# Decay differences as one full-height matmul on rows laid out by DMA, and ScalarE's own silu, in a Mamba2 and spline-FFN layer

## The edit

The four extra rows of bf16 parts that a slot needs are no longer selected by products. GpSimd splits A_cum alone (earlier, in slot 18), and SyncE writes the parts and exp(A_cum) to DRAM and loads them back, spread over partitions: `segl` (A_cum by column as stationary rows, with -1 rows) and `segr` (0/1 rows and A_cum as moving rows), two stores and 24 + 8 loads in each iteration. A slot's difference is then one product of 512 columns. exp(A_cum) comes into `e_sb` by DMA with its rows repeated, in place of four products and a ScalarE copy in each quarter. GpSimd writes the fixed patterns of `segl` and `segr` once, in iteration 0. ScalarE applies Silu itself for the six convolution outputs, the four gates z and FFN gates 6 and 7; gates 0 to 5 stay tanh. The factors 0.5 that went with tanh are taken out, and the tails' orders change.

```diff
+SPLIT_SLOT = 18
-ACT_TAIL = [("GT", 6), ("CT", 4), ("CT", 5), ("ZT", 0), ("CT", 0), ("GT", 7), ("SQ", 0),
-            ("SQ", 1), ("CT", 1), ("BT", 0), ("ZT", 1), ("SQ", 2), ("ZT", 2),
+ACT_TAIL = [("GT", 6), ("CT", 4), ("CT", 5), ("SQ", 0), ("ZT", 0), ("GT", 7), ("CT", 0),
+            ("SQ", 1), ("BT", 0), ("ZT", 1), ("CT", 1), ("SQ", 2), ("ZT", 2),
             ("CT", 2), ("SQ", 3), ("ET", 0), ("SS", 0), ("ZT", 3), ("CT", 3), ("DD", 0)]
-DVE_TAIL = [("GM", 6), ("YS", 0), ("C", 4), ("Y", 0), ("C", 5), ("Z", 0), ("C", 0), ("Y", 1), ("GM", 7),
-            ("CB", 0), ("Y", 2), ("C", 1), ("Z", 1), ("Y", 3), ("Z", 2), ("C", 2),
-            ("Z", 3), ("C", 3), ("FIN", 0), ("XT", 0)]
+DVE_TAIL = [("GM", 6), ("YS", 0), ("Y", 0), ("Y", 1), ("GM", 7), ("CB", 0), ("Y", 2), ("Y", 3), ("FIN", 0),
+            ("XT", 0)]
...
+            def spread(s):
+                sp.wait_ge(sm["parts_ready"], s + 1)
+                sp.dma_start(a_dram[s].rearrange("(p t) -> p t", p=R3), a3[:]).then_inc(sm["st_parts"], 16)
+                sp.wait_ge(sm["exp_acum"], s + 1)
+                sp.dma_start(e_dram[s].rearrange("(p t) -> p t", p=HEADS),
+                             dl[0:HEADS, :]).then_inc(sm["st_exp"], 16)
+                sp.wait_ge(sm["st_parts"], 16 * (s + 1))
+                sp.wait_ge(sm["st_exp"], 16 * (s + 1))
+                if s:
+                    sp.wait_ge(sm["y_off"], NQ * s)
+                for n in range(8):
+                    rows = bass.AP(e_dram[s].tensor, n * ST, [[0, HDIM], [8 * ST, XB], [1, ST]])
+                    sp.dma_start(e_sb[HDIM * n:HDIM * n + HDIM, :, :], rows).then_inc(sm["ld_e"], 16)
+                if s:
+                    sp.wait_ge(sm["seg_psum"], 32 * s)
+                else:
+                    sp.wait_ge(sm["pattern"], 5)
+                for n in range(4):
+                    base, h0 = 32 * n, 16 * (n // 2) + n % 2
+                    for c in range(REP):
+                        row = HEADS * c + h0
+                        tall = bass.AP(a_dram[s].tensor, row * ST, [[2 * ST, 4], [8 * ST, 2], [1, ST]])
+                        sp.dma_start(segl[base + 4 * c:base + 4 * c + 4, n, :, :], tall).then_inc(sm["ld_rows"], 16)
+                        flat = bass.AP(a_dram[s].tensor, row * ST, [[P, NQ], [2 * ST, 8], [1, P]])
+                        m = base + 4 * REP + c
+                        sp.dma_start(segr[m:m + 1, :, :, :].rearrange("p q f (j l) -> p q (f j) l", j=4),
+                                     flat).then_inc(sm["ld_rows"], 16)
             load_x(1)
+            spread(0)
             for s in range(1, NST - 1):
                 load_x(s + 1)
+                spread(s)
                 store(s - 1)
                 load_res(s)
...
                 if k == 0:
-                    pe.wait_ge(sm["a3_ready"], r + 1)
+                    pe.wait_ge(sm["ld_rows"], 16 * N_SEG * (r + 1))
...
-                nc.tensor.matmul(bank[:, :].rearrange("p (h l) -> p h l", h=4), a3n[:, c], rep(heads, P),
-                                 start=True, stop=False, skip_group_check=True)
-                for j in range(4):
-                    h = head(g, j)
-                    last = nc.tensor.matmul(bank[:, j * P:(j + 1) * P], sel[:, h:h + 1].broadcast_to([R3, P]),
-                                            a3[:, c], start=False, stop=True, skip_group_check=True)
+                n, f = row_group(g)
+                last = nc.tensor.matmul(bank[:, :], segl[:, n, f, q * P:(q + 1) * P], segr[:, q, f, :],
+                                        start=True, stop=True)
...
-                            for j in range(XB):
-                                last = nc.tensor.matmul(pm[:, j * P:(j + 1) * P], selq[:, j * P:(j + 1) * P],
-                                                        e3[:, cols(q)], start=True, stop=True)
-                            last.then_inc(sm["e_psum"], 1)
...
+                    nc.scalar.activation(gz[:, j, :], pj[pj_bank(B, "Z", j)][:], ACT.Silu).then_inc(sm["gate_tanh"], 1)
                 elif kind in ("C", "CT"):
                     act.wait_ge(sm["tap_done"], CB * s + j + 1)
-                    slot = tanh_slot(s, B, "C", j)
-                    nc.scalar.activation(slot, acc[:, j, :], ACT.Tanh, scale=0.5).then_inc(sm["silu_tanh"], 1)
...
+                    nc.scalar.activation(u[:, j, :], acc[:, j, :], ACT.Silu).then_inc(sm["u_ready"], 1)
...
-                            nc.scalar.activation(e_sb[:].rearrange("p a b -> p (a b)"), pm[:],
-                                                 ACT.Copy).then_inc(sm["e_ready"], 1)
...
                 if not B:
                     pool.wait_ge(sm["w_trans"], len(W_GROUPS))
                     Gp.memset(xpad[:].rearrange("p a b c -> p (a b c)"), 0.0).then_inc(sm["pad_zero"], 1)
+                    pool.wait_ge(sm["in_low"], 1)
+                    pool.wait_ge(sm["out_w"], XB)
+                    pool.wait_ge(sm["ld_const"], 16 * N_CONST)
+                    st.did(Gp.memset(segl[:].rearrange("p n f t -> p (n f t)"), 0.0))
+                    st.wait()
+                    for n in range(4):
+                        rows = slice(32 * n, 32 * n + 5 * REP)
+                        Gp.memset(segl[rows, n, :, :].rearrange("p f t -> p (f t)"), -1.0).then_inc(sm["pattern"], 1)
+                        pool.wait_ge(sm["pattern"], n + 1)
...
+                    Gp.tensor_tensor(segr[:].rearrange("p q f (j l) -> p (q f) j l", j=4),
+                                     bass.AP(own, 0, [[w, P], [0, 2 * NQ], [1, 4], [0, P]]), one,
+                                     ALU.mult).then_inc(sm["pattern"], 1)
```

More of the change, by code:

```diff
@@ L112, with by_silu, freed_by @@
 BY_ACT = ("DT", "X")
+SILU_J = 6
+def by_silu(kind, j):
+    return kind == "Z" or kind == "GATE" and j >= SILU_J
+def freed_by(kind, j):
+    return "pj_act" if kind in BY_ACT else "gate_tanh" if by_silu(kind, j) else "pj_dve"
 def m_by_dve(k):
@@ L125, in pj_bank, with pj_freed @@
     return pj_index(B, kind, j) % PJ_BANKS[B]
-def pj_freed(B, upto, by_act):
-    return sum((k in BY_ACT) == by_act for k, _ in PJ[B][:upto + 1])
-N_ACT, N_DVE = pj_freed(True, NPJ - 1, True), pj_freed(True, NPJ - 1, False)
+def pj_freed(B, upto, by):
+    return sum(freed_by(k, i) == by for k, i in PJ[B][:upto + 1])
+N_ACT, N_DVE = pj_freed(True, NPJ - 1, "pj_act"), pj_freed(True, NPJ - 1, "pj_dve")
 def pj_count(s, B, kind, j):
-    by_act = kind in BY_ACT
-    return (N_ACT if by_act else N_DVE) * s + pj_freed(B, pj_index(B, kind, j), by_act)
+    by = freed_by(kind, j)
+    if by == "gate_tanh":
+        return tanh_made(s, B, kind, j)
+    return (N_ACT if by == "pj_act" else N_DVE) * s + pj_freed(B, pj_index(B, kind, j), by)
 def pj_made(s, B, kind, j):
@@ L164, in head, with row_group @@
     return 8 * (g // 2) + 2 * j + g % 2
+def row_group(g):
+    return 2 * (g // 4) + g % 2, g // 2 % 2
 def w_groups():
@@ L189, in spline_unit @@
     return slice(0, P // 2), 512 * n, min(512 * n + 512, WROW)
-N_CONST = 6 + 2 * REP
+N_CONST = 4 + 2 * REP
+N_SEG = 8 * REP
 class Steps:
@@ L236, in mamba_ffn_kernel @@
         causal = sb("causal", [P, P])
-        sel = sb("sel", [R3, HEADS], BF16)
-        selq = sb("selq", [R3, INTER], BF16)
+        own = sb("own", [P, 5 * REP - 3])
         ones = sb("ones", [P, P])
@@ L300, in mamba_ffn_kernel @@
         gm = sb("gm", [P, NQ, P])
-        e_sb = sb("e_sb", [P, XB, P])
+        segr = sb("segr", [P, NQ, 2, 4 * P], BF16)
+        segl = sb("segl", [P, 4, 2, ST], BF16)
+        e_sb = sb("e_sb", [P, XB, ST])
         xpad = sb("xpad", [P, 2, HEADS, 2 * HDIM])
@@ L328, in weight_parts @@
                 w = slice(a0, a0 + 2)
-                return wdn[:, w, :], None, ps[:, :].rearrange("p (a h) -> p a h", a=2), 0.5
+                scale = 0.5 if a0 < SILU_J else 1.0
+                return wdn[:, w, :], None, ps[:, :].rearrange("p (a h) -> p a h", a=2), scale
             o = (kind == "up") * FFN
@@ L332, in weight_parts @@
             return wgu_h[:, b0, c], wgu_l[:, b0, c], ps[:, 0:n], 1.0
+        a_dram = [nc.dram_tensor(f"a_parts{s}", [R3 * ST], BF16, kind="Internal").ap() for s in range(NST)]
+        e_dram = [nc.dram_tensor(f"e_rows{s}", [HEADS * ST], F32, kind="Internal").ap() for s in range(NST)]
         w_dram = [nc.dram_tensor(f"spline_w{i}", [P * WROW], F32, kind="Internal").ap() for i in range(3)]
@@ L350, in mamba_ffn_kernel @@
         xn_ready var_ready rstd_ready xnt_high pj_done pj_act pj_dve
-        tap_done silu_tanh u_ready gate_tanh f_used o_used
-        dt_exp dt_log ad_ready scan_done dt_ready decay_ready exp_acum a3_ready e3_ready
+        tap_done u_ready gate_tanh f_used o_used
+        dt_exp dt_log ad_ready scan_done dt_ready decay_ready exp_acum parts_ready
+        st_parts st_exp ld_rows ld_e pattern
         tt_psum tt_ready g_psum gm_ready b_psum b_ready et_psum et_ready
         xt_psum xpad_ready xdec_ready seg_psum seg_read l_ready m_dve m_pool m_used
```

(127 more changed lines are left out.)

27 lines of the change are left out of this document (5 added, 22 removed).

## The program it belongs to

```python
xn = layernorm(x)
# branch 1: Mamba2 (32 heads of 16, state 128)
gate, hBC, dt = split(xn @ in_proj_w.T, [512, 1280])
hBC = silu(causal_conv4(hBC) + conv_b)
xs, B, C = split(hBC, [512, 640])
dt = clip(softplus(dt + dt_bias), 0, 100)
A_cum = cumsum(-exp(A_log) * dt)              # within a chunk
L[l, s] = exp(A_cum[l] - A_cum[s])  for l >= s, else 0
Y_diag = ((C @ B.T) * L) @ (xs * dt)
Y_off  = (C @ state) * exp(A_cum)
y = (Y_diag + Y_off + D * xs) * silu(gate)
y = y * rsqrt(mean(y * y) + eps) * norm_w
mamba = y @ out_proj_w.T
# branch 2: FFN, its weights rebuilt from control points by a cubic spline
ffn = (silu(xn @ gate_w.T) * (xn @ up_w.T)) @ down_w.T
out = x + mamba + ffn
```

## The kernel as it stood

| what | value |
|---|---|
| median of 3 runs | 971.46 us (970.77 to 971.87) |
| the profiled execution | 969.13 us, its span 967.4 us |
| PE busy | 881.5 us (91%) |
| DVE busy | 678.2 us (70%) |
| ACT busy | 579.8 us (60%) |
| POOL busy | 430.3 us (44%) |
| granted TensorE clock, mean | 0.98 |
| a table load of ScalarE (two in an iteration, before Ln and before Exp) | 1.283 us |
| load of 256 KB by SP, issue to landing | 3.1 us |

### One profiled run, no edit

The page is one execution under the profiler, slowest core; times in us unless marked ns, Lnnn a source line. Parts: engine busy times, 40 slices in busy tenths (PEclk is TensorE's granted clock), DMA queues, the critical chain, the costliest instruction groups (busy, mean ns, idle before and its releaser), DMA issues.

```text
span 967.4 us, 16378 instructions
## 1 busy us (share of the span) xinstructions
PE 881.5 (91%) x6377; PEld 620.9 (64%) x6377; DVE 678.2 (70%) x999; ACT 579.8 (60%) x1084; POOL 430.3 (44%) x366
## 2 busy tenths in 40 slices
PE   1989989999899989999899989999989998999896
PEld 1478756676566855677566765667556675667554
DVE  6267477784878667795877848786676958678555
ACT  1474477636675385745777376754857456763682
POOL 4050663453527263272635545372632726254352
PEclk9999999999999999999999999999999999999998
DMA  4430000002000020001000020000200010000100
GB/s 143 144 140 1 22 1 2 1 0 67 1 1 1 1 66 1 1 2 54 12 2 1 1 66 1 1 1 3 65 1 1 1 45 1 1 1 1 45 1 22
DMA packets 18811, 22.34 MB, mean 23 GB/s; under 512 B 2384, under 2 KB 17840, under 8 KB 18352
## 3 DMA queue, kind: packets, MB, share of 16 engines
q1 hardware_dynamic: 18736, 21.32, 6.7%
HBM read 13.95 MB, written 7.36 MB: 22 GB/s over the span
## 4 chain that ended last, share of the span: by engine, by line
PE 68%; DVE 17%; issue 7%; ACT 5%; POOL 1%; DMA 0%; SPq 0%; DVEq 0%; ACTq 0%; POOLq 0%
PE ps L509 25%; PE ps L517 15%; PE ps L560 6%; DVE acc L1049 5%; PE ps L537 5%; PE ps L541 4%; PE ps L703 4%; DVE lm L373 2%; PE ps L469 2%; ACT lm L866 2%; PE ps L568 2%; ACT lm L868 2%; PE ps L711 2%; DVE inter L1072 1%; DVE y L1037 1%
## 5 line engine op out<-in xcount | busy, mean ns | idle before, releaser
L373 DVE TENSOR_TENSOR lm<-lm,gm 128x512 f32<-128x512 f32 x200 | 176.4, 885 | 118.7 <-ACT lm L868 118.5
L866 ACT ACTIVATE lm<-ps 128x512 f32<-128x512 f32 x256 | 151.7, 593 | 156.0 <-PE ps L541 155.2
L868 ACT ACTIVATE lm<-lm 128x512 f32<-128x512 f32 x256 | 161.6, 631 | 8.0
L1049 DVE SCALAR_TENSOR_TENSOR acc<-pre,cw,acc 128x512 f32<-128x512 f32 x144 | 151.1, 1049 | 9.3 <-ACT halo L821 9.2
L373 POOL TENSOR_TENSOR lm<-lm,gm 128x512 f32<-128x512 f32 x56 | 75.0, 1339 | 166.5 <-ACT lm L868 166.5
L560 PE MATMUL ps<-lm,xpad 128*32 128x128 f32 x2048 | 110.0, 290 | 23.9 <-DVE y L1037 15.3
L517 PE MATMUL ps<-wdn,inter 128*128 128x256 f32 x512 | 125.3, 388 | 0.0
L780 ACT ACTIVATE th<-ps 128x512 f32<-128x512 f32 x96 | 57.3, 597 | 92.7 <-PE ps L509 92.3
L509 PE MATMUL ps<-xnt_h,wgu_h 128*128 128x512 f32 x256 | 107.3, 419 | 5.3 <-DVE gz L1090 3.3
L541 PEld LDWEIGHTS ps<-a,sel 96*128 96x128 bf16 x1024 | 79.5, 98 | 42.8 <-issue 11.9
L537 PE MATMUL ps<-sel,a3n 96*128 96x512 bf16 x256 | 99.7, 390 | 5.8 <-DVE xpad L1030 5.8
(11 more groups left out here) (172 smaller groups left out, 1535.0 us busy)
## 6 DMA issues: line engine op xcount, KB each, us to landing
xin<-in_hidden_states SPq DMA_DIRECT2D x16, 256.0 KB, 3.9
res<-in_hidden_states SPq DMA_DIRECT2D x16, 256.0 KB, 3.1
out<-res SPq DMA_DIRECT2D x16, 256.0 KB, 2.5
spline_w<-wv SPq DMA_DIRECT2D x3, 1032.0 KB, 4.9
raw_in<-in_in_proj_w SPq DMA_DIRECT2D x1, 1376.0 KB, 7.1
gz<-spline_w SPq DMA_DIRECT2D x1, 1024.0 KB, 5.3
raw_in<-spline_w SPq DMA_DIRECT2D x1, 1024.0 KB, 5.3
wv<-spline_w SPq DMA_DIRECT2D x1, 1024.0 KB, 4.9
```

The source lines that it names most:

```text
L373: return eng.tensor_tensor(slot, slot, gm[:, k // G, :].unsqueeze(1).broadcast_to([P, 4, P]), ALU.mult)
L866: nc.scalar.activation(slot, pseg[k % 2][:], ACT.Relu, scale=-1.0).then_inc(sm["seg_read"], 1)
L868: nc.scalar.activation(slot, slot, ACT.Exp, scale=-1.0).then_inc(sm["l_ready"], 1)
L1049: ins = V.scalar_tensor_tensor(a, pre[:, j % 2, :, k:k + ST_B], cw[:, j, k:k + 1], a, ALU.mult, ALU.add)
```

## Measured

The edit saved 1.6% of the run time.

956.88 us (median of 4 runs, 953.21 to 957.98) against 971.66 us: a ratio of 0.9844, interval 0.9821 to 0.9867. The kernel is faster by 1.6%, about 15 us of the 43 us forecast.

What follows compares the result with a forecast made beforehand. The prediction took TensorE, busy 91% of the span, to bound the steady part. Its terms, -56 - 11 - 10 + 12 + 22 = -43 us, led from 971.66 us to a forecast of 928 us, range 904 to 950 us.

Steps and rivals of the forecast that it cites:

- the cost at the start: Kernel start: GpSimd's patterns, then 24 row transfers, hold TensorE's first difference product until 131 us, 22 us later.
- the steady part: Between two projections, TensorE bounds the chain of waits: 56, 11 and 10 us gained, 12 us given back.
- Products removed: In 256 slots, four narrow products (0.22 us) go, 56 us; four exponential products in 32 quarters, 11 us; all on the chain.
- the rival that the prediction named: Slots bound by ScalarE and VectorE steps: 67 us vanish, longer start stays, about 985 us; chance of slower 0.06.
- Silu as a gain of 10 us: Mostly in the tails: fewer VectorE passes, a third of TensorE's waits for y sum and gate product gained, 10 us.
- The allowance of 12 us: Shorter slots wait more often for VectorE's convolution taps; ScalarE gets two more 1.28 us table loads per iteration: 12 us back.

## Looking back

### Why the prediction was wrong

It foretold 928 us; the kernel took 956.9. The mechanism of the gain and the cost at the start were right, and the steady part was sized wrong: it gave 37 us instead of 65. In the two profiled executions the start grew by 21.4 us, the slots of iterations 1 to 7 shrank by 32.4 us and their tails by 5.0 us, and the last iteration kept its length: 16 us in all.

**The main cause of the measured outcome.** The two parts of the change pull in opposite directions. With the DMA-laid rows alone the kernel took 943.5 us, 27.5 us under before. With ScalarE's silu alone it took 988.3 us, 17 us over before, and on top of the rows it cost 13 us. Silu costs because of where one of its two additional table loads per iteration falls: in front of an iteration's first Exp. In the same ScalarE queue, behind that Exp, stand the copies of the new tile's transposed input; VectorE's low part of it waits for them, and the projection that TensorE takes next waits for that. Brought forward into ScalarE's idle stretch by one Exp on a 128x1 tile, the load cost nothing that shows: 941.6 us, 15.3 us under the kernel after.

**Products removed: right in size, not everywhere gained.** The narrow products were priced at 0.22 us in each of 256 slots and the exponentials at 0.33 us per quarter, 67 us. In the traces every undisturbed slot of iterations 1 to 7 is shorter by 0.22 to 0.32 us, those with an exponential product by 0.4 to 0.6. Of 59 us due in these iterations the rows part alone delivered 562.5 - 518.7 = 44 us; the other 15 were given back in slots 2 to 18, where TensorE then waited longer for other engines: its wait for VectorE's y sum rose from 15.3 to 29.0 us. So the rival that the prediction named, slots bound by ScalarE and VectorE so that the 67 us vanish, came true in part. (Its terms add up to 995 us, not to the 985 written.)

**The last iteration gave nothing.** The prediction spread the saving over all 256 slots, and 8 us of it belong to the last 32. These have no fill beside them and took 45.0 us before and 45.4 us after. TensorE's busy time in them fell from 38.1 to 33.9 us and the stage became no shorter. ScalarE's relu and exp (593 and 631 ns) are due in each slot, 39 us of the 45, here in the windows before and after (us, busy us of PE, PEld, DVE, ACT and POOL, granted clock, DMA share, GB/s):

```profile
900.00:945.00 45.00, 38.09 (x458) 22.40 (x455) 27.74 (x43) 37.10 (x65) 19.59 (x15) 1.00 0.08 25
```

```profile
884.00:929.00 45.00, 33.86 (x310) 15.13 (x308) 28.54 (x42) 35.89 (x61) 18.17 (x15) 0.89 0.08 25
```

That ScalarE is the limit there was not tried by itself, and it isn't busy all the time (37.1 and 35.9 of 45 us). A second candidate shows in the clock: full before, and at 1.2 GHz for 10 us of the 45 after. The low clock fell into the first two quarters, which became 0.7 and 1.2 us longer; the last two, at full clock in both kernels, became 0.6 and 0.9 us shorter, where 2.1 us were priced for each. How much each of the two took stays open.

**Silu as a gain of 10 us: half of it, and the wrong place.** The prediction counted a third of TensorE's waits for VectorE's y sum and gate product as gained, mostly in the tails. VectorE's busy time in a tail fell from 23.6 to 11.6 us, yet a tail became only 0.7 us shorter, 5 us in all, and 3 of these 5 came with the rows alone. TensorE was busy in all of it after the change, and in 31.1 of 32.1 us before; the prediction took the waits of the whole span for waits of the tail. The windows of one tail, before and after (same columns):

```profile
642.40:674.54 32.14, 31.14 (x177) 25.36 (x178) 23.63 (x32) 12.22 (x24) 15.19 (x14) 1.00 0.00 1
```

```profile
639.50:670.87 31.37, 31.37 (x178) 26.11 (x178) 11.62 (x19) 13.34 (x25) 5.28 (x6) 1.00 0.15 21
```

**The allowance of 12 us: this step failed.** The prediction gave back 12 us of the steady part for VectorE's passes, which would be waited for more often, and for two more table loads of ScalarE in each iteration; 26 us were given back. It took the table loads for 1.28 us of an engine with idle time, without asking which instruction stands behind the load. Of the 26 us, out of 59 due in the slots of iterations 1 to 7, 15 were lost with the rows part alone and 11 more with silu (530.1 - 518.7); the 11 came back with the table loaded early (518.5). The clock took part: in the kernel with silu alone TensorE's wait for the new tile's transposed input grew from 3.0 to 12.0 us over seven iterations, and the granted clock was at 1.2 GHz for 69 us, against 39 us before. That an idle TensorE is granted the low clock shows most plainly at the start of the kernel after, where it was busy for 1.5 of 20.6 us at a granted clock of 0.50 (columns as above):

```profile
113.40:134.00 20.60, 1.51 (x7) 0.99 (x6) 0.69 (x1) 0.38 (x1) 6.19 (x2) 0.50 0.04 10
```

The Trainium skill, in "TensorE: Matmul & The Clock Gate" (Part 1: The HAM clock gate), has the clock at half rate as the state after idling; this row agrees.

**The start: right, with some luck.** The prediction had TensorE's first difference product wait for GpSimd's patterns and then for 24 row transfers, 22 us later than before; 21.4 us were measured (112.7 to 134.1 us). The path was as forecast, but terms of the sum were off and cancelled in part: the memsets of `segl` took 7.5 us instead of 4, the pass over `segr` 7.0 instead of 8.3, the issue of the transfers 14 instead of 11, and the first product came 1.5 us after the last issue instead of 3. With the patterns written in GpSimd's earlier idle time the first product came 10.5 us sooner, and the kernel was 12.8 us faster.

**What stays open.** Which engine holds slots 3 to 18 has no single answer in these runs. With two of VectorE's three convolution passes left out of both kernels, the change's gain shrank from 15 to 7 us; with two products in each iteration moved from GpSimd to VectorE besides, it was 8 us. In the kernel after, the first of these edits cut TensorE's wait for the y sum from 26.9 to 13.7 us and brought one of 14.7 us for GpSimd's products (3.9 us before the edit); the second took that one to 2.9 us and the y sum back to 26.2. VectorE's y sum, which releases the first product of a quarter, is the wait that recurs.

### What to carry to other kernels

Before pricing a table load at its length, look at which instruction it stands in front of, and what stands behind that in the same queue; if the engine idles shortly ahead, a tiny activation of the coming table puts the load there. A saving on the busiest engine counts only in the stages where the chain runs through it: price it stage by stage, and those without other work apart (here the last 32 of 256 slots, which gave nothing). Layouts that are written once still cost the end if the first consumer waits for them; write them where their engine is idle.

### What the runs showed of the hardware

A table load of ScalarE took 1.28 us, and nothing else lay between relu and Exp: in the kernel after, relu ended at 241.83 us, the load began at 241.85 and Exp at 243.14. The Trainium skill, in "ScalarE: Activation LUTs" (What ACT_TABLE_LOAD costs), adds a drain of about 1380 ns to each switch; this trace doesn't show it, and here the measurement decides.

VectorE's passes of one shape differ with what GpSimd does. In the kernel after, a normalizing pass took 0.40 us, and the next of its kind 1.36 us, while a GpSimd product ran that had started before it (287.64 to 288.97 us); it ended 0.14 us after that product:

```profile
287.64 1.33 POOL L396 TENSOR_TENSOR lm<-lm,gm 128x512 f32<-128x512 f32 x1 [1.28 <-ACT lm L912]
...
286.83 0.40 DVE L978 TENSOR_SCALAR xin<-xin,mv,rstd 128x256 f32<-128x256 f32 x1
287.15 0.68 DVE L396 TENSOR_TENSOR lm<-lm,gm 128x512 f32<-128x512 f32 x1
287.75 1.36 DVE L978 TENSOR_SCALAR xin<-xin,mv,rstd 128x256 f32<-128x256 f32 x1
289.04 0.67 DVE L1072 TENSOR_TENSOR y<-y,ps 128x512 f32<-128x512 f32 x1
```

The Trainium skill, in "SBUF — State Buffer" (SBUF: two separate sides), says that the two engines take turns at a shared port for whole instructions; these rows agree.

In the kernel after, a transfer of a row to one partition held SP's queue for 0.62 us, one to four partitions for 0.47 us, so that 24 of them took 14 us to issue, where the prediction had 11.
